# A second convolution block of the state-space mixer projected once, its taps applied by four scaled evictions and three GpSimd additions

### Which function is being tuned?

```python
h = layernorm(x) * (1 + ca) + sa
zxbcdt = h @ in_proj_w.T                  # 128 -> 772
z, xBC, dt = split(zxbcdt)                # 256, 512, 4
# causal depthwise convolution over time with 4 taps, for each of 512 channels
xBC = silu(sum(conv_w[:, j] * shift(xBC, 3 - j) for j in range(4)) + conv_b)
xs, B, C = split(xBC)                     # 256, 128, 128
# scan over time: state = state * exp(dt * A) + dt * x * B ; y = C . state
y = (scan(xs, B, C, dt) + D * xs) * silu(z)
x = x + ga * (rmsnorm(y) * norm_w @ out_proj_w.T)
```

### Which lines change?

The second block of x is now flat too, and moves to slot 2. ScalarE evicts its bank four times, each time scaled by one tap's column: once into the block's own place, three times, shifted, into a new buffer `part`. In slot 3 GpSimd adds the three parts, one after the other and before the rest of its slot; then ScalarE applies the Silu. The B block stays in slot 1 with twelve passes. The C block has its twelve passes in slots 2 (six) and 3 (six, early). The slots thus have, behind the z projection, 3, 12, 3 + 6 and 6 passes of 512 columns, where they had 3, 12, 12 and 12. The first slot of the next sequence also waits for the new Silu. The set-up loads and turns one more row of taps, and the arena grows for `part`.

```diff
-        taps = sb("taps", [P, NTAP]); raw = sb("raw", [P, 4 + SEQ])
+        taps = sb("taps", [P, 2 * NTAP]); part = sb("part", [P, NTAP - 1, SEQ]); raw = sb("raw", [P, 4 + SEQ])
...
+            def add_taps(f):
+                for k_, j in enumerate((2, 1, 0)):
+                    wait(pool, "f_ev", ring["conv", f, 2] + 1)
+                    wait(pool, "s_add", (NTAP - 1) * f + k_)
+                    g_.tensor_tensor(xc[:, f % 2, 1, :], xc[:, f % 2, 1, :], part[:, j, :], ALU.add).then_inc(S["s_add"], 1)
+
             def body_then(s, b, c, between=None):
+                if 0 <= b + 1 < NB and c == 3:
+                    add_taps(b + 1)
                 body(s, b, c)
...
+            def second_leaves(f):
+                n = ring["conv", f, 2]
+                wait(act, "f_mm", n + 1)
...
+                wait(act, "s_add", (NTAP - 1) * f)
+                ac.activation(xc[:, f % 2, 1, :], bank[n % 2][:], ACT.Copy, scale=taps[:, 2 * NTAP - 1:2 * NTAP])
+                for j in range(NTAP - 1):
+                    late = NTAP - 1 - j
+                    ins = ac.activation(part[:, j, late:SEQ], bank[n % 2][:, 0:SEQ - late], ACT.Copy, scale=taps[:, NTAP + j:NTAP + j + 1])
+                ins.then_inc(S["f_ev"], 1)
...
                 if front and c == 2:
                     wait(act, "s_tap", (NTAP - 1) * (f + 1))
                     ac.activation(xc[:, f % 2, 0, :], xc[:, f % 2, 0, :], ACT.Silu, bias=conv_b[:, 0:1]).then_inc(S["x_tap"], 1)
-                if front and c:
-                    n = ring["conv", f, c]
+                if front and c == 2:
+                    second_leaves(f)
+                if front and c == 3:
+                    wait(act, "s_add", (NTAP - 1) * (f + 1))
+                    ac.activation(xc[:, f % 2, 1, :], xc[:, f % 2, 1, :], ACT.Silu, bias=conv_b[:, 1:2]).then_inc(S["x_tap"], 1)
+                if front and c in (1, 3):
+                    n, blk = ring["conv", f, c], {1: 2, 3: 3}[c]
...
-                    ac.activation(xc[:, f % 2, c, :], bank[n % 2][:], ACT.Silu, bias=conv_b[:, c:c + 1]).then_inc(S["f_ev"], 1)
+                    ac.activation(xc[:, f % 2, blk, :], bank[n % 2][:], ACT.Silu, bias=conv_b[:, blk:blk + 1]).then_inc(S["f_ev"], 1)
...
-                    wait(pe, "x_tap", b + 1)
+                    wait(pe, "x_tap", 2 * (b + 1))
...
-                if front and c:
-                    conv(f, c, (0, 1))
+                if front and c == 1:
+                    conv(f, 1, (0, 1))
+                if front and c == 2:
+                    flat(f, 2)
+                if front and c == 3:
+                    conv(f, 3, (2, 3))
...
                 if front and c == 0:
-                    flat(f)
-                if front and c:
-                    conv(f, c, (2, 3))
+                    flat(f, 0)
+                if front and c == 1:
+                    conv(f, 1, (2, 3))
+                if front and c == 2:
+                    conv(f, 3, (0, 1))
```

More of the change, by code:

```diff
@@ L70, in __init__ @@
         self.attn_b = sb("attn_b", [P, 2])
-        self.arena = sb("arena", [P, 19824])
+        self.arena = sb("arena", [P, 21632])
         self.x_keep = nc.dram_tensor("x_keep", (NB, P, NC * D), F32).ap()
@@ L134, in mixer @@
         zs = sb("zs", [P, 2, NC - 1, DI]); zs_last = sb("zs_last", [P, 3, DI]); xn1 = sb("xn1", [P, 2, NC, D]); xc = sb("xc", [P, 2, 4, SEQ])
-        wc_hi = sb("wc_hi", [P, NTAP, 3 * P], F32R); wc_lo = sb("wc_lo", [P, NTAP, 3 * P], F32R); wx_hi = sb("wx_hi", [P, P], F32R); wx_lo = sb("wx_lo", [P, P], F32R)
-        taps = sb("taps", [P, NTAP]); raw = sb("raw", [P, 4 + SEQ])
+        wc_hi = sb("wc_hi", [P, NTAP, 3 * P], F32R); wc_lo = sb("wc_lo", [P, NTAP, 3 * P], F32R); wx_hi = sb("wx_hi", [P, 2 * P], F32R); wx_lo = sb("wx_lo", [P, 2 * P], F32R)
+        taps = sb("taps", [P, 2 * NTAP]); part = sb("part", [P, NTAP - 1, SEQ]); raw = sb("raw", [P, 4 + SEQ])
         h_hi = sb("h_hi", [P, 2, 4 + SEQ], F32R); h_lo = sb("h_lo", [P, 2, 4 + SEQ], F32R)
@@ L164, in mixer @@
         cw, wx = xc[:, 1, :, P:], zs[:, 1, 0:2, :].rearrange("p c d -> p (c d)")
-        tap_rows = xc[0:1, 1, :, 0:P]
+        tap_rows = [xc[0:1, 1 - i, :, 0:P] for i in range(2)]
         k.sems((
             "c_in", "c_in1", "x_in0", "x_in1", "x_in2", "w_in0", "w_in1", "w_in2", "aw_in", "pad_in", "r_out") + tuple(f"rows_in{b}" for b in range(NB)) + (
-            "set_pool", "set_diag", "set_pick", "c_cu", "c_mm", "c_mod", "c_row_mm", "c_row", "c_gate", "c_rk", "w_mul", "w_hi", "w_lo",
+            "set_pool", "set_diag", "set_pick", "c_cu", "c_mm", "c_mod", "c_row", "c_gate", "c_rk", "w_mul", "w_hi", "w_lo",
             "f_mm", "f_ev", "l1_st", "l1_ag", "l1_ve", "l1_rs", "l1_nm", "l1_xn", "h_lo", "res_1", "res_2", "res_x", "s_wog",
@@ L172, in mixer @@
             "s_xmm", "s_lmm", "s_amm", "s_aev", "s_xdt", "s_lt", "s_mt", "s_xdw", "s_ymm", "s_smm", "s_y1", "s_y2", "s_yz", "s_state", "s_sd",
-            "s_ss", "s_rr", "s_tap", "x_tap", "o_x", "l2_st", "l2_ag", "l2_ve", "l2_rs", "l2_xn", "r_mx", "r_mi"))
-        assert at[0] <= 19824
+            "s_ss", "s_rr", "s_tap", "x_tap", "s_add", "o_x", "l2_st", "l2_ag", "l2_ve", "l2_rs", "l2_xn", "r_mx", "r_mi"))
+        assert at[0] <= 21632
         BEGIN, END = -2 * NC - 2, NT + 4
@@ L247, in gpsimd_program @@
             g_.memset(raw[:, 0:4], 0.0)
+            for j in range(NTAP - 1):
+                g_.memset(part[:, j, 0:NTAP - 1], 0.0)
             g_.memset(k.eps[:], EPS)
@@ L334, in scalar_program @@
                 act.dma_start(dst, a[key]).then_inc(S["w_in0"], 16)
-            act.dma_start(tap_rows, a["conv_w"][0:1, :, 0:P]).then_inc(S["w_in1"], 16)
+            for i in range(2):
+                act.dma_start(tap_rows[i], a["conv_w"][0:1, :, i * P:(i + 1) * P]).then_inc(S["w_in1"], 16)
             act.dma_start(cw, a["conv_w"][:, :, P:]).then_inc(S["w_in1"], 16)
@@ L364, in flat_leaves @@
                 ac.activation(raw[:, 3:3 + SEQ], bank[n % 2][:], ACT.Copy).then_inc(S["f_ev"], 1)
+            def second_leaves(f):
+                n = ring["conv", f, 2]
+                wait(act, "f_mm", n + 1)
+                if f >= 2:
+                    wait(act, "s_ymm", NC * (f - 1))
+                if f == 1:
+                    wait(act, "w_lo", NTAP + 2)
+                wait(act, "s_add", (NTAP - 1) * f)
+                ac.activation(xc[:, f % 2, 1, :], bank[n % 2][:], ACT.Copy, scale=taps[:, 2 * NTAP - 1:2 * NTAP])
+                for j in range(NTAP - 1):
+                    late = NTAP - 1 - j
+                    ins = ac.activation(part[:, j, late:SEQ], bank[n % 2][:, 0:SEQ - late], ACT.Copy, scale=taps[:, NTAP + j:NTAP + j + 1])
+                ins.then_inc(S["f_ev"], 1)
             def normed(g):
@@ L380, in body @@
                     ac.activation(wz_hi[:], wz[:], ACT.Copy).then_inc(S["w_hi"], 1)
-                    ac.activation(wx_hi[:], wx[:, 0:P], ACT.Copy).then_inc(S["w_hi"], 1)
+                    ac.activation(wx_hi[:], wx[:, 0:2 * P], ACT.Copy).then_inc(S["w_hi"], 1)
                     for j in range(NTAP):
@@ L384, in body @@
                         ac.activation(wc_hi[:, j, :], cw[:, j, :], ACT.Copy).then_inc(S["w_hi"], 1)
-                    act.wait_ge(S["c_row_mm"], 1)
+                    act.wait_ge(S["c_mm"], 2)
                     for h, at in enumerate((4, 5, 6, 2)):
@@ L492, in body @@
                     dve.wait_ge(S["w_in0"], 64)
-                    dve.wait_ge(S["w_in1"], 32)
+                    dve.wait_ge(S["w_in1"], 48)
                     for j in range(NTAP):
@@ L497, in body @@
                     v.tensor_tensor(wz_lo[:], wz[:], wz_hi[:].bitcast(F32), ALU.subtract).then_inc(S["w_lo"], 1)
-                    v.tensor_tensor(wx_lo[:], wx[:, 0:P], wx_hi[:].bitcast(F32), ALU.subtract).then_inc(S["w_lo"], 1)
+                    v.tensor_tensor(wx_lo[:], wx[:, 0:2 * P], wx_hi[:].bitcast(F32), ALU.subtract).then_inc(S["w_lo"], 1)
                 if s == -4:
@@ L515, in body @@
                 if s == -3:
-                    dve.wait_ge(S["c_mm"], 2)
+                    dve.wait_ge(S["c_mm"], 3)
                     cols = bank[3][:, 0:32].rearrange("p (i b) -> p i b", i=4)
@@ L519, in body @@
                     v.tensor_copy(mod[:, 1, 0::3, :], cols[:, 0::2, :]).then_inc(S["c_mod"], 1)
-                    v.tensor_copy(taps[:], bank[3][:, 32:32 + NTAP]).then_inc(S["c_mod"], 1)
+                    v.tensor_copy(taps[:], bank[3][:, 32:32 + 2 * NTAP]).then_inc(S["c_mod"], 1)
                     dve.wait_ge(S["c_mod"], 4)
@@ L713, in z, with flat @@
                 split3(bank[n % 2][:, 0:DI + NH], h_hi[:, f % 2, at], h_lo[:, f % 2, at], wz_hi[:], wz_lo[:], True, True).then_inc(S["f_mm"], 1)
-            def flat(f):
-                n = ring["conv", f, 0]
+            def flat(f, c):
+                n = ring["conv", f, c]
                 wait(pe, "f_ev", n - 1)
                 wait(pe, "w_lo", 2)
```

(20 more changed lines are left out.)

### What did one profiled run look like?

How to read it: one execution, slowest core, us unless ns; L and a number is a source line. 1 busy time by engine, 2 the same in 40 slices (tenths; PEclk the granted TensorE clock), 3 DMA queues, 4 the chain that set the end, 5 groups by cost and what they waited for, 6 DMA issues and landing times.

```text
span 587.4 us, 13809 instructions
## 1 busy us (share of the span) xinstructions
PE 526.8 (90%) x3457; PEld 442.7 (75%) x3457; DVE 448.5 (76%) x1657; ACT 338.9 (58%) x917; POOL 285.9 (49%) x348
## 2 busy tenths in 40 slices
PE   5779999999999999988999999735999999999492
PEld 3558888888888888765777777625999999999240
DVE  2767989999898888985899999972666666666077
ACT  4768676777777584434656655412656566665144
POOL 2143443536352524430166666772676766666143
PEclk9789999999999999998999999955999999999697
DMA  8299999999400000004611111112222222222563
GB/s 273 72 293 164 173 161 176 159 159 157 104 20 2 18 1 20 19 19 142 193 39 37 39 39 39 48 54 53 65 69 72 70 67 74 65 72 56 164 176 109
DMA packets 76395, 54.79 MB, mean 93 GB/s; under 512 B 10524, under 2 KB 69408, under 8 KB 76184
## 3 DMA queue, kind: packets, MB, share of 16 engines
q1 hardware_dynamic: 70352, 43.39, 37.9%
q0 software_dynamic: 4320, 8.99, 4.6%
q10 hardware_dynamic: 1640, 1.45, 0.7%
HBM read 40.62 MB, written 31.58 MB: 123 GB/s over the span
## 4 chain that ended last, share of the span: by engine, by line
PE 64%; DVE 19%; issue 7%; ACT 3%; DMA 3%; POOL 2%; ACTq 1%; DVEq 0%; SPq 0%; POOLq 0%
PE bank L1869 12%; PE bank L1887 11%; PE bank L703 5%; PE bank L705 5%; PE bank L704 4%; PE bank L821 4%; PE bank L818 3%; DVE nmx L1501 2%; PE bank L750 2%; PE bank L842 2%; PE bank L761 2%; PE bank L828 2%; PE bank L813 2%; PE bank L743 2%; DVE x L1525 2%
## 5 line engine op out<-in xcount | busy, mean ns | idle before, releaser
L1333 POOL DMA_INDIRECT results<-arena x71 | 76.0, 1070 | 54.6 <-ACT arena L1432 50.1
L1869 PE MATMUL bank<-front,arena 128*128 128x128 f32 x568 | 78.4, 282 | 1.1 <-issue 0.5
L1293 POOL DMA_INDIRECT queue<-arena,pos x64 | 63.0, 984 | 29.0 <-issue 13.8
L1887 PE MATMUL bank<-h_all,front 128*128 x568 | 75.6, 276 | 0.1
L1869 PEld LDWEIGHTS bank<-front,arena 128*128 128x128 f32 x568 | 70.6, 195 | 4.4 <-issue 2.8
L301 POOL TENSOR_TENSOR arena<-arena,half_neg 128x1 f32<-128x1 f32 x32 | 17.6, 549 | 115.6 <-ACT arena L462 115.6
L1887 PEld LDWEIGHTS bank<-h_all,front 128*128 128x128 f32 x568 | 69.4, 193 | 0.3 <-issue 0.3
L1651 DVE COPY arena<-arena 128x516 f32 x71 | 35.9, 505 | 42.5 <-PE bank L1869 35.6
L1426 ACT ACTIVATE front<-bank 128x128 f32<-128x128 f32 x71 | 19.7, 278 | 53.9 <-PE bank L1860 53.5
L703 PE MATMUL bank<-h_hi,wc_hi 128*128 128x512 f32 x96 | 44.7, 465 | 3.0 <-ACT arena L456 3.0
L1664 DVE TENSOR_SCALAR front<-bank,arena 128x128 f32<-128x128 f32 x142 | 42.9, 343 | 4.8 <-PE bank L1869 4.5
(11 more groups left out here) (284 smaller groups left out, 1450.2 us busy)
## 6 DMA issues: line engine op xcount, KB each, us to landing
queue<-in_pad_rows SPq DMA_DIRECT2D x8, 2178.0 KB, 36.4
arena<-queue SPq DMA_DIRECT2D x71, 66.0 KB, 1.9
rows<-mod_rows SPq DMA_DIRECT2D x8, 384.0 KB, 6.5
x_keep<-x SPq DMA_DIRECT2D x8, 256.0 KB, 2.9
arena<-in_w SPq DMA_DIRECT2D x1, 2048.0 KB, 9.0
h_all<-in_w SPq DMA_DIRECT2D x1, 2048.0 KB, 8.1
h_all<-results SPq DMA_DIRECT2D x8, 256.0 KB, 5.0
arena<-results SPq DMA_DIRECT2D x8, 256.0 KB, 4.9
```

What stands on the lines that cost most here:

```text
L1293: pool.indirect_dma_start(k.queue, bass.IndirectOffsetOnAxis(ap=pos[:, s, i, c0 + j:c0 + j + 1], axis=0), row[:, s * NC + c0 + j, i, :], N ...
L1333: pool.indirect_dma_start(k.results, bass.IndirectOffsetOnAxis(ap=xg[:, c, D:D + 1].bitcast(I32), axis=0), yw[:, c, :], None).then_inc(S[f ...
L1869: mm = t_.matmul(bank[(2 if g < NG // 2 else 6) + p][:, g * P:g * P + P], wc[:, p, g * P:g * P + P], xt[:, p, :], start=True, stop=True)
L1887: mm = t_.matmul(bank[4 + p][:, 0:D], ht[:, p, g * P:g * P + P], w2[:, e, g, :], start=(g == 0), stop=(g == NG - 1))
```

### What were the times without the change?

| what | value |
|---|---|
| measured, median of 3 | 588.84 us (586.23 to 589.61) |
| profiled execution | 589.27 us, span 587.4 us |
| PE busy | 526.8 us, 90% |
| DVE busy | 448.5 us, 76% |
| ACT busy | 338.9 us, 58% |
| POOL busy | 285.9 us, 49% |
| the chain that ended last | PE 64%, DVE 19%, issue 7%, ACT 3%, DMA 3%, POOL 2% |
| the reciprocal root on POOL, L301 | mean 549 ns of one |
| stretch 121.99 to 128.64 us (slot 0) | PE 6.65, DVE 5.83, ACT 4.53, POOL 2.73 us busy |
| stretch 128.64 to 135.29 us (slot 1) | PE 6.65, DVE 6.27, ACT 6.57, POOL 1.65 us busy |
| stretch 135.29 to 143.45 us (slot 2) | PE 8.16, DVE 7.04, ACT 6.12, POOL 4.53 us busy |
| stretch 143.45 to 150.22 us (slot 3) | PE 6.58, DVE 6.61, ACT 3.46, POOL 3.74 us busy |

### What did the forecast say?

TensorE was taken as the mixer's limit; 0.9 us lost to the longer chain plus 0.4 us made 1.3 us a sequence, 9 us over seven steady ones, plus the first sequence's own wait: 597 us expected, range 585 to 606.

### Faster or slower?

Run time went up by 6.3%.

The changed kernel takes 624.91 us (median of 10 runs, 618.96 to 627.48), the kernel before 587.81 us (10 runs): ratio 1.0628, 95% interval 1.0594 to 1.0662. It is 37 us slower, more than four times the loss of the forecast. The profiled execution took 623.28 us, its span is 621.5 us.

A forecast was written before the change was run, and what follows sets the result against it.

The forecast's parts named there:

- this wait: Ahead of the first sequence: it adds its own wait to the loss of the seven steady ones; no size given.
- That the matrix passes leave TensorE, 2.1 us a sequence: Slots 2 and 3: nine passes fewer, 0.23 us each, cut TensorE's own work by about 2.1 us, to 12.8 us.
- That the longer chain turns the gain into a loss: Slot 2 to next slot 0: start at about 15.8 us against 14.9, 0.9 us lost a sequence, not 2.1 won.
- The evictions: Behind the first flat block's Silu at 5.7 us: four at about 0.6 us each, ending at 8.1 us.
- the residual addition: GpSimd, ahead of the new additions: 1.55 us, ending at 10.9 us from the start of slot 2.
- The additions: GpSimd in slot 3: three chained at 1.1 to 1.3 us each, ending at 14.2 to 14.8 us.
- That the late VectorE and ScalarE work costs another 0.4 us in the next slot: Slot 3's layer-norm root moves behind the additions; late gating and square hold up slot 0's first z evictions: some 0.4 us.
- that TensorE's waits cost no more than their own length: Mixer: TensorE's work is 12.8 us and the next slot starts at 15.8 us; no clock term is added.

### Why the loss was more than four times the forecast one

**The main cause.** The change lets GpSimd add up the taps of one channel block in three chained additions before each sequence's first slot. They take 4.58 us together and end so late that TensorE stands still for 2.33 us, and TensorE's granted clock falls behind that wait: in the steady part the first slot then ran at 0.55 to 0.79 of full speed and took 8.1 to 11.2 us where it had taken 6.6 us. With unused passes put into that wait alone, and everything else kept, the clock stayed at 1.00, that slot took 6.75 us, and the kernel took 604.16 us and not 624.91. So the clock costs about 20 of the 37 us: 20.8 by these two medians, 19.8 when each is taken against the kernel before as measured beside it (37.1 and 17.3 us above it). It is a lower bound, because the fall ahead of the first sequence stayed in that run. With the additions cut to 8 columns, which leaves most of the taps out of the sum, the kernel took 579.81 us, 7 us less than the kernel before beside it (586.88): without the late additions there is neither the 2.33 us wait nor the fall.

**Where the 34.1 us between the two profiled spans lie** (621.5 and 587.4 us). Up to the first slot of the second sequence, 5.2 us (70.80 against 65.61 us): TensorE waited 4.52 us ahead of the first sequence where it had waited 0.78, and the slot behind took 6.93 us at a clock of 0.53 where it had taken 4.39 us at 1.00. The forecast had named this wait and given it no figure. In the six sequences behind it 28.0 us (196.73 against 168.73 us); with the last wait filled the same six took 176.66 us, so 7.9 us of the 28.0 are the longer chain at full clock, and 20.1 us are the clock. The rest of the program, 0.9 us.

**That the matrix passes leave TensorE, 2.1 us a sequence: right as work, too high as a gain.** The slot that lost three passes went from 7.50 to 6.81 us, 0.23 us a pass. But in the slot that lost six, these six had stood just where VectorE does the decay work that TensorE's output product needs. With the short additions TensorE waited 0.85 us there, and a sequence won 1.3 us. Nine passes at 0.23 us were counted as if TensorE had nothing to wait for in their place.

**That the longer chain turns the gain into a loss: right.** The forecast put the start of the next sequence at 15.8 us behind the start of slot 2; it was 16.09 us (156.15 to 172.24), against 14.93 before. The evictions ended at 7.8 us (8.1 forecast) and the additions began at 10.1 us (10.9), mostly because the residual addition took 1.09 us here and not 1.55. The additions were mis-sized: 4.58 us where 3.3 to 3.9 us was taken from two other additions of 512 columns. Those two had taken 1.09 and 1.55 us, and three at 1.55 would have made 4.65 us, so the range of 1.1 to 1.3 us for one had left out the slower row; in the chain each took 1.26 to 1.77 us. That the two errors nearly cancel is luck. The Trainium skill (GPSIMD Engine Reference, section 3.1) puts a two-input addition of 2048 f32 columns at 4497 ns on this engine, from which 1.1 us for 512 is an estimate. The residual addition, 1.09 us, agrees with it; the chained ones are above it.

**That the late VectorE and ScalarE work costs another 0.4 us in the next slot: about a fourth of that.** With the clock held, that slot took 6.75 us against 6.65. All direct effects together made a sequence 29.5 us long where it was 28.2. That is 1.3 us, the very sum that was forecast, but by luck: it was 0.9 and 0.4 us in the forecast, and 1.2 and 0.1 us in the runs.

**The step that failed: that TensorE's waits cost no more than their own length.** The forecast left TensorE idle for about 3 us a sequence (its work down to 12.8 us, the next slot at 15.8); 2.33 and 0.85 us came. But the sum stopped where TensorE starts again, and took the work behind it at the old rate: nothing was put down for the clock, which cost 1.5 to 4.6 us a sequence. In the kernel before, its longest such wait in the steady part was 0.2 us and the granted clock was 1.00 in every one of these slots, so the rows of the steady part showed only one level. In the changed kernel, after a wait of 2.33 us, the pair of transposes took 0.69 us where it takes 0.42. From 203.12 to 212.00 us the granted clock was 0.50, the lower of the two levels, 1.2 of 2.4 GHz, though TensorE did not wait once. The Trainium skill (TensorE: Matmul & The Clock Gate, section "What's actually happening") says that the throttled state is the default and that activity is what releases it. The trace agrees as far as that the clock fell behind the idle wait and stayed up when the wait was filled with passes.

The trace of the kernel before had shown this price once, ahead of its steady part:

```profile
32.46 0.50 PE L703 MATMUL bank<-h_hi,wc_hi 128*128 128x512 f32 x1 [2.97 <-ACT arena L456]
...
33.16 0.63 PE L705 MATMUL bank<-h_lo,wc_hi 128*128 128x512 f32 x1
...
36.66 0.39 PE L705 MATMUL bank<-h_lo,wc_hi 128*128 128x512 f32 x1
```

Behind a wait of 2.97 us the same pass took 0.63 us and later 0.39 us; from 33.16 to 36.15 us the granted clock was 0.50. The page of that profile shows it too: in the second and third of its 40 slices, where TensorE was busy for 7 tenths of the time, the clock row stood at 7 and 8 tenths.

**The range, 585 to 606 us,** would have held both runs with the waits filled (604.16 us with the last wait filled, 605.36 us with both), but not the 624.91 us of the change. Even these lie well above the 597 us that was expected, in part for the first sequence, to which no figure was given: with the last wait filled, the first slot of the second sequence began 6.2 us later than in the kernel before.

### What carries over to other kernels?

When a change gives the limiting TensorE a new wait of some microseconds, the wait is not the whole price: ask what the clock does behind it, and look in the old trace for what stood behind its longest waits. Here 2.33 us of waiting cost another 1.5 to 4.6 us, once a sequence; 0.9 us alone cost nothing more. Before moving work to an idle engine, write down its chain in program order to the instruction that waits for its end: GpSimd was busy for less than half of the span, but the three additions could start only 10 us into a 15 us stretch. And before taking passes out, look which other engine's work they cover. A cheap test tells the two prices of a wait apart: fill the wait with unused passes and look whether the stretch behind it gets shorter.

### What did the runs show of the hardware that was not expected?

- Work that computes nothing can make a kernel faster: 18 unused passes of 256 columns in each of seven slots took the time from 624.91 to 604.16 us.
- The same wait does not always cost the same. Behind equal waits of 2.33 us, with a wait of up to 0.9 us ahead of each, one slot took 8.14 us at a clock of 0.79, another 11.24 us at 0.55. Before the first sequence, a wait of 2.97 us was followed by a clock of 0.53 in the changed kernel (32.29 to 35.00 us), and in the run with the additions over 8 columns by one of 1.00; there a wait of 2.05 us behind it cost nothing either. What decides it no run here shows. The runs of the changed kernel lie 8.5 us apart (618.96 to 627.48), those of the kernel before 3.5 us. Of the lines below the first line is the changed kernel's, and the other two are from the run with the short additions:

```profile
32.29 0.69 PE L733 MATMUL bank<-h_hi,wx_hi 128*128 128x512 f32 x1 [2.97 <-ACT arena L486]
...
33.99 0.49 PE L733 MATMUL bank<-h_hi,wx_hi 128*128 128x512 f32 x1 [2.97 <-ACT arena L486]
...
40.55 0.44 PE L773 MATMUL bank<-ident,arena 128*128 128x128 f32 x2 [2.05 <-ACT arena L486]
```

- Of three equal additions on GpSimd, each of 512 columns from two SBUF operands, the third took longest: 1.27, 1.26 and 1.76 us in the slot shown, and the third cost 1.74 to 1.75 us in five sequences where the median of all is 1.27 us. Why was not tried.
